# Near chunks first in a unit, shifted by ScalarE; far maxima as one negated instruction per tile

**Profile.** How to read it: one execution, slowest core, us unless ns; L and a number is a source line. 1 busy time by engine, 2 the same in 40 slices (tenths; PEclk the granted TensorE clock), 3 DMA queues, 4 the chain that set the end, 5 groups by cost and what they waited for, 6 DMA issues and landing times. The chain is left out here.

```text
span 3234.8 us, 49442 instructions
## 1 busy us (share of the span) xinstructions
PE 3019.9 (93%) x11698; PEld 1818.2 (56%) x11698; DVE 2829.6 (87%) x5565; ACT 1787.4 (55%) x3734; POOL 704.1 (22%) x1160
## 2 busy tenths in 40 slices
PE   4599999999999999999999999999999999599998
PEld 3355555555556555555555555555555555255554
DVE  5499999999999999999999999999999999366666
ACT  1366656666666565656666656565666665233332
POOL 0022212222222122222222222122222222133333
PEclk8799999999999999999999999999999999799999
DMA  3422222222222222222222222222222210144452
GB/s 124 126 69 64 64 64 64 64 64 64 64 64 64 64 64 64 64 64 63 50 62 62 64 64 64 64 64 64 64 64 62 62 41 16 42 107 105 109 108 61
DMA packets 187265, 221.69 MB, mean 69 GB/s; under 512 B 21144, under 2 KB 123680, under 8 KB 182432
## 3 DMA queue, kind: packets, MB, share of 16 engines
q1 hardware_dynamic: 185504, 215.49, 26.5%
q0 software_dynamic: 1536, 4.20, 0.3%
HBM read 93.25 MB, written 25.69 MB: 37 GB/s over the span
## 5 line engine op out<-in xcount | busy, mean ns | idle before, releaser
L361 PE MATMUL n_pO<-n_pr,n_va 128*65 128x512 f32 x2048 | 1060.0, 599 | 75.3 <-ACT n_pr L431 50.2
L431 ACT ACTIVATE n_pr<-n_pT 128x512 f32<-128x512 f32 x1024 | 595.8, 596 | 449.5 <-PE n_pT L347 291.1
L343 PE MATMUL n_pT<-n_qs,n_ks 128*128 128x512 f32 x1536 | 776.9, 587 | 0.0
L446 POOL TENSOR_TENSOR n_wX<-n_T,n_C 128x192 f32<-128x192 f32 x512 | 290.8, 568 | 1886.8 <-DVE n_T L483 1461.5
L324 PE MATMUL n_pS<-n_ks,n_qs 128*128 128x512 f32 x2048 | 595.1, 413 | 26.7 <-DVE n_fmax L476 15.3
L343 PEld LDWEIGHTS n_pT<-n_qs,n_ks 128*128 128x128 f32 x1536 | 288.8, 190 | 391.3 <-issue 382.2
L500 DVE COPY_PREDICATED n_X<-n_low_bits,n_X 128x752 f32<-128x752 uint8 (+2 forms) x384 | 435.9, 1135 | 18.7
L361 PEld LDWEIGHTS n_pO<-n_pr,n_va 128*65 128x65 f32 x2048 | 255.8, 136 | 323.7 <-issue 118.4
L324 PEld LDWEIGHTS n_pS<-n_ks,n_qs 128*128 128x128 f32 x2048 | 361.5, 190 | 119.8 <-issue 61.1
L500 DVE COPY_PREDICATED n_X<-n_high_bits,n_X 128x640 f32<-128x640 uint8 (+2 forms) x384 | 390.4, 1017 | 0.9 <-ACT n_X L399 0.6
L473 DVE TENSOR_REDUCE n_fmax<-n_pS 128x1 f32<-128x512 f32 x512 | 346.3, 676 | 14.7 <-PE n_pS L324 14.7
(11 more groups left out here) (135 smaller groups left out, 3845.7 us busy)
## 6 DMA issues: line engine op xcount, KB each, us to landing
n_hTb<-hT_scratch SPq DMA_DIRECT2D x32, 1024.0 KB, 4.9
n_ks<-n_hi SPq DMA_DIRECT2D x256, 128.0 KB, 2.4
n_ks<-n_lo SPq DMA_DIRECT2D x256, 128.0 KB, 2.4
n_qs<-n_hi SPq DMA_DIRECT2D x128, 128.0 KB, 2.3
n_qs<-n_lo SPq DMA_DIRECT2D x128, 128.0 KB, 2.4
attnT_scratch<-n_oraw SPq DMA_DIRECT2D x128, 128.0 KB
aT<-attnT_scratch SPq DMA_DIRECT2D x32, 512.0 KB, 4.6
rc<-recip_scratch SPq DMA_DIRECT2D x64, 256.0 KB, 8.6
```

Source lines behind the costliest of these rows:

```text
L343: pe.matmul(bank[:, 0:IW], ks[:, c * 128:(c + 1) * 128], m.qs[pp][h][:, part * IW:(part + 1) * IW], start=(j == 0), stop=False)
L361: pe.matmul(m.pO[0:DH + 1, 0:IW], m.va[pp][:, c, h, :], m.pr[c % RING][:, 0:IW], start=(c == 0), stop=(c == CHUNKS - 1)).then_inc(pv_done, 1)
L431: act.activation(m.pr[c % RING][:, 0:IW], m.pT[c % 2][:, 0:IW], ACT.Exp).then_inc(exp_done, 1)
L446: gp.tensor_tensor(wX[:, t, 0:W], T[:, t, :], C[:, t, 0:W], ALU.subtract).then_inc(w_made, 1)
```

**Timings so far.**

- time, median of 3 runs: 3231.22 us
- the profiled execution: own time, span: 3236.45 us, 3234.8 us
- busy in the span: PE 93%, DVE 87%, ACT 55%, POOL 22%
- busy from 1000 to 2000 us: PE 972.39, DVE 951.35, ACT 617.22, POOL 211.86 us
- granted TensorE clock there: 1.00

**Task.**

```python
sim = jnp.einsum('bid,bjd->bij', q, k) * scale
G = jax.nn.sigmoid(sim)                                   # in _cope
P = jnp.flip(jnp.cumsum(jnp.flip(G, -1), -1), -1)
P = jnp.minimum(P, T_MAX - 1)                             # T_MAX = 64
E = jnp.einsum('bnc,ct->bnt', q, pos_emb)
w = P - jnp.floor(P)
bias = w * take(E, ceil(P)) + (1 - w) * take(E, floor(P))
attn = softmax(sim + bias, axis=-1)
out = jnp.einsum('bij,bjd->bid', attn, v)
```

**Change tried.** Each unit's chunks are taken with the two near ones first. Ahead of their transposes ScalarE adds the negated row maximum to zs in place, tile by tile, so that these chunks need no matmul with rb. The far maximum becomes one instruction over 832 columns, negated, and the merge of its two halves goes. The maximum is kept negated from there on, so the constant beside rb is 1 and not -1. GpSimd's waits on the moves are grouped by tile.

```diff
@@ pe_logits
-        if c < FCH:
+        if c < NCH:
+            if c == 0:
+                pe.wait_ge(z_shifted, g + 1)
+            for t in range(NB):
+                last = pe.transpose(bank[:, t * 128:(t + 1) * 128], zs[s % 4][:, t, c * 128:(c + 1) * 128], ident[:, :])
+        else:
             for j, ks in enumerate(m.ks[pp][h]):
-                pe.matmul(bank[:, 0:IW], ks[:, c * 128:(c + 1) * 128], m.qs[pp][h][:, part * IW:(part + 1) * IW],
-                          start=(j == 0), stop=False)
-            if c == 0:
+                pe.matmul(bank[:, 0:IW], ks[:, (c - NCH) * 128:(c - NCH + 1) * 128],
+                          m.qs[pp][h][:, part * IW:(part + 1) * IW], start=(j == 0), stop=False)
+            if c == NCH:
                 pe.wait_ge(row_set, g + 1)
             last = pe.matmul(bank[:, 0:IW], m.onesR[:, :], m.rb[:, :], start=False, stop=True)
-        else:
-            pe.matmul(bank[:, 0:IW], m.onesR[:, :], m.rb[:, :], start=True, stop=False)
-            for t in range(NB):
-                last = pe.matmul(bank[:, t * 128:(t + 1) * 128], zs[s % 4][:, t, (c - FCH) * 128:(c - FCH + 1) * 128],
-                                 ident[:, :], is_transpose=True, start=False, stop=(t == NB - 1))
@@ new on ScalarE
+    def act_shift(act, g, s, tiles):
+        act.wait_ge(row_top, g + 1)
+        for t in tiles:
+            last = act.activation(zs[s % 4][:, t, :], zs[s % 4][:, t, :], ACT.Identity, bias=m.top[:, t:t + 1])
+        if NB - 1 in tiles:
+            last.then_inc(z_shifted, 1)
@@ pool_fractions
         if t >= 2:
-            gp.wait_ge(moved, 6 * g + 2 * t - 3)
+            gp.wait_ge(moved, 6 * g + 2 * (t - 1))
         gp.tensor_tensor(wX[:, t, 0:W], T[:, t, :], C[:, t, 0:W], ALU.subtract).then_inc(w_made, 1)
-        if t >= 2:
-            gp.wait_ge(moved, 6 * g + 2 * t - 2)
@@ dve_top
-        if 0 in halves:
-            dve.wait_ge(S_ready, g * NB + t + 1)
-            dve.reduce_max(m.fmax[s % 2][:, t:t + 1], sl[:, 0:512], AX)
-        if 1 in halves:
-            dve.wait_ge(S_read, g * NB + t + 1)
-            dve.reduce_max(m.fmax[s % 2][:, NB + t:NB + t + 1], sl[:, 512:FAR], AX).then_inc(S_max, 1)
+        dve.wait_ge(S_ready, g * NB + t + 1)
+        dve.wait_ge(S_read, g * NB + t + 1)
+        dve.reduce_max(m.fmax[s % 2][:, t:t + 1], m.pS[(s * NB + t) % 2][:, 0:FAR], AX, negate=True).then_inc(S_max, 1)
@@ dve_far_top (gone), dve_row_top
-        dve.tensor_tensor(m.top[:, :], fmax[:, 0:NB], fmax[:, NB:2 * NB], ALU.max).then_inc(far_top, 1)
-        dve.tensor_tensor(nf[:, :, 0], m.top[:, :], m.zmax[:, :], ALU.max).then_inc(nf_hi, 1)
-        dve.tensor_tensor(m.top[:, :], m.top[:, :], m.zmax[:, :], ALU.max).then_inc(row_top, 1)
+        dve.scalar_tensor_tensor(m.top[:, :], m.zmax[:, :], -1.0, fmax[:, :], ALU.mult, ALU.min).then_inc(row_top, 1)
+        dve.scalar_tensor_tensor(nf[:, :, 0], m.zmax[:, :], -1.0, fmax[:, :], ALU.mult, ALU.min).then_inc(nf_hi, 1)
@@ ScalarE's slot
             exp(5)
+            if after:
+                act_shift(act, *after, (0, 1))
             exp(6)
+            if after:
+                act_shift(act, *after, (2, 3))
             scores(2)
@@ VectorE's slot
             move(5)
-            top(2, 0)
             move(4)
-            top(2, 1)
+            top(2)
             move(3)
-            top(3, 0)
             move(2)
-            top(3, 1)
+            top(3)
             move(1)
             move(0)
```

More of the change, by code:

```diff
@@ L217, in near_attention @@
     FAR = N - W
-    FCH = (N - ZW) // 128
+    NCH = ZW // 128
     EX = ZW - W
@@ L228, in near_attention @@
     bias_ready, logits_summed = sem("bias_ready"), sem("logits_summed")
-    far_top, row_top, nf_hi, nf_ready = sem("far_top"), sem("row_top"), sem("nf_hi"), sem("nf_ready")
+    row_top, nf_hi, nf_ready, z_shifted = sem("row_top"), sem("nf_hi"), sem("nf_ready"), sem("z_shifted")
     row_mm, row_set = sem("row_mm"), sem("row_set")
@@ L252, in near_attention @@
              for part, bits in ((m.high_bits, (3, 4, 5)), (m.low_bits, (0, 1, 2))) for byte, bit in enumerate(bits)}
+    key_chunk = [(c + CHUNKS - NCH) % CHUNKS for c in range(CHUNKS)]
     def place(s):
@@ L360, in pe_values @@
         pe.wait_ge(exp_done, g * CHUNKS + c + 1)
-        pe.matmul(m.pO[0:DH + 1, 0:IW], m.va[pp][:, c, h, :], m.pr[c % RING][:, 0:IW], start=(c == 0),
+        pe.matmul(m.pO[0:DH + 1, 0:IW], m.va[pp][:, key_chunk[c], h, :], m.pr[c % RING][:, 0:IW], start=(c == 0),
                   stop=(c == CHUNKS - 1)).then_inc(pv_done, 1)
@@ L368, in act_scores @@
             ge(act, C_ready, 2 * (g - 1))
-            ge(act, logits_ready, (g - 3) * CHUNKS)
+            ge(act, logits_ready, (g - 4) * CHUNKS + NCH)
         act.wait_ge(S_ready, g * NB + t + 1)
@@ L466, in dve_covered, with dve_top @@
         dve.tensor_tensor(consts["most"][:, :], consts["most"][:, :], C[:, :, 0], ALU.max).then_inc(covered, 1)
-    def dve_top(dve, g, s, t, halves=(0, 1)):
-        sl = m.pS[(s * NB + t) % 2]
-        if 0 in halves:
-            dve.wait_ge(S_ready, g * NB + t + 1)
-            dve.reduce_max(m.fmax[s % 2][:, t:t + 1], sl[:, 0:512], AX)
-        if 1 in halves:
-            dve.wait_ge(S_read, g * NB + t + 1)
-            dve.reduce_max(m.fmax[s % 2][:, NB + t:NB + t + 1], sl[:, 512:FAR], AX).then_inc(S_max, 1)
+    def dve_top(dve, g, s, t):
+        dve.wait_ge(S_ready, g * NB + t + 1)
+        dve.wait_ge(S_read, g * NB + t + 1)
+        dve.reduce_max(m.fmax[s % 2][:, t:t + 1], m.pS[(s * NB + t) % 2][:, 0:FAR], AX, negate=True).then_inc(S_max, 1)
     def dve_guard(dve, g):
@@ L540, in dve_row_top @@
     def dve_row_top(dve, g, s):
-        nf = m.nf[s % 2]
+        nf, fmax = m.nf[s % 2], m.fmax[s % 2]
+        dve.wait_ge(S_max, NB * (g + 1))
         dve.wait_ge(logits_summed, g + 1)
-        dve.wait_ge(far_top, g + 1)
+        ge(dve, z_shifted, g)
         ge(dve, row_mm, g - 1)
-        dve.tensor_tensor(nf[:, :, 0], m.top[:, :], m.zmax[:, :], ALU.max).then_inc(nf_hi, 1)
-        dve.tensor_tensor(m.top[:, :], m.top[:, :], m.zmax[:, :], ALU.max).then_inc(row_top, 1)
+        dve.scalar_tensor_tensor(m.top[:, :], m.zmax[:, :], -1.0, fmax[:, :], ALU.mult, ALU.min).then_inc(row_top, 1)
+        dve.scalar_tensor_tensor(nf[:, :, 0], m.zmax[:, :], -1.0, fmax[:, :], ALU.mult, ALU.min).then_inc(nf_hi, 1)
+        dve.wait_ge(row_top, g + 1)
         dve.wait_ge(nf_hi, g + 1)
-        dve.wait_ge(row_top, g + 1)
         dve.tensor_tensor(nf[:, :, 32], m.top[:, :], nf[:, :, 0].bitcast(FP32), ALU.subtract).then_inc(nf_ready, 1)
@@ L697, in low, with top @@
                     dve_low(dve, pj[0], pj[2][k])
-            def top(t, *halves):
+            def top(t):
                 if front:
-                    dve_top(dve, *front, t, halves or (0, 1))
+                    dve_top(dve, *front, t)
             def move(bit):
@@ L712, in slot @@
                 dve_covered(dve, mid[0])
-                dve_far_top(dve, *mid)
                 dve_guard(dve, mid[0])
@@ L788, in __init__ @@
         self.zs = [sb(f"zs{i}", [128, N]) for i in range(4)]
-        self.fmax, self.top, self.zmax = two("fmax", [128, 8]), sb("top", [128, 4]), sb("zmax", [128, 4])
+        self.fmax, self.top, self.zmax = two("fmax", [128, 4]), sb("top", [128, 4]), sb("zmax", [128, 4])
         self.pr = [sb(f"pr{i}", [128, 512]) for i in range(RING)]
@@ L863, in _ @@
             link(dve.tensor_copy(m.identR[:, :], consts["ident"][:, :]))
-            link(dve.tensor_scalar(m.onesR[:, :], consts["ident"][:, :], 0.0, -1.0, ALU.mult, ALU.add))
+            link(dve.tensor_scalar(m.onesR[:, :], consts["ident"][:, :], 0.0, 1.0, ALU.mult, ALU.add))
             link(dve.tensor_scalar(m.nf[0][:, :, :], consts["ident"][:, :].unsqueeze(1).broadcast_to([128, 4, 128]), 0.0, None, ALU.mult))
```

**Estimate beforehand.** VectorE was taken to set the pace of the loop. Saving 45 to 50 us on it, less 20 to 25 us of new waits for ScalarE's copy, gave about 25 us: 3206 us, range 3172 to 3236.

**After the run.** New time over old: 1.0084, so slower.

The changed kernel takes 3259.01 us (median of 4 runs, 3257.99 to 3259.98) against 3231.94 us for the kernel before on the same chip (4 runs): ratio 1.0084, 95% interval 1.0066 to 1.0101. It is 27 us slower, 0.21 us in each of the 128 units. The profiled execution took 3259.45 us, its span is 3257.8 us.

A forecast was written before the change was run, and what follows sets the result against it.

The forecast's parts named there:

- VectorE sets the pace: In the loop of 128 units, VectorE's idle time was put down to itself or issue, none to TensorE or ScalarE.
- relief of TensorE buys little: Row matmul ahead of the transposes goes: perhaps 0.46 us a unit, off the pace-setting path, so little gain.
- The saving by fewer instructions: On VectorE, single far maxima and no merge: some 0.35 to 0.4 us a unit, 45 to 50 us in all.
- The new wait of the third maximum for ScalarE's copy: 0.5 us or more in units without a lo subtraction, near zero in others; on average 0.15 to 0.2 us.
- ScalarE's part: Four added shifts of 256 columns before the third tile's scores, about 0.3 us each, 1.1 to 1.4 us together.
- The way to slower that was forecast: Third maximum waits 0.7 us in every unit: 90 us against 45 saved, 3276 us; chance of slower 0.13.
- The step that failed: At the third maximum, VectorE was taken to be ready at about 1525.0, the copy to end at about 1525.5.

The follow-up runs named there:

- the low bits: The changed kernel with the instruction that makes the low bits moved from ahead of the first two moves to between them: 3247.70 us, ratio 1.0041.

**Why the prediction was wrong.**

The forecast was 25 us faster; the kernel became 27 us slower.

- That VectorE sets the pace and that relief of TensorE buys little held. TensorE's busy time from 1000 to 2000 us fell from 972 to 940 us and the kernel still got slower; with VectorE's and GpSimd's parts put back as before, which keeps that relief, it took 3227.51 us, 6 us less than before.
- The saving by fewer instructions was sized well: 0.24 us a unit forecast for the four maxima and 0.25 measured, 0.16 for the merge and 0.14 measured, about 49 us over 128 units.
- The new wait of the third maximum for ScalarE's copy came where it was forecast, in the units without a lo subtraction (12 of 48), but smaller than the 0.15 to 0.2 us a unit taken: 2.4 us of idle in 48 units, 0.05 a unit; with the lost overlap the second move's time to the next start rose by 0.09. ScalarE's part was taken too low, 1.1 to 1.4 us for the four shifts: two of them in a row took 0.91 us listed, about 1.6 us for the four from start to start. The way to slower that was forecast, a wait of 0.7 us in every unit, isn't what came.
- **The step that failed** is the one that let VectorE arrive earlier "with the first half-maximum gone from between its two moves". It took the removal of that instruction for time won and gave its sum no term for two moves with nothing between them, a bare pair. Each move reads and writes what the move ahead wrote, and the program lets it wait for that move: in a bare pair it started 0.15 us after the listed end of the one ahead (1516.27 against 1515.21 + 0.91). An independent maximum between them started about 0.1 us before that end, and the second move then had nothing left to wait for. With the maxima gone from two such places, the first and third move hold VectorE 0.27 and 0.26 us longer, 0.53 us a unit, more than the 0.43 that the fewer instructions, the merge and the row top save. **This is the main cause**: with that order alone (and GpSimd's waits to match), and every instruction of before, the kernel took 3270.95 us, 37 us more than before, and with the halves back between the moves in the changed kernel, and GpSimd's waits as before, all the loss was gone (3227.51 us).
- A second cost had no term in the sum: GpSimd starts its pairs when the guard is done and takes as long as ever, while VectorE, done sooner with the first two maxima, meets them over 0.42 us in the lo subtraction, and not over 0.28 as before. That cost 0.10 us a unit there, and the bits 0.05 (0.03 of it in the high bits, which meet GpSimd in the units without a lo subtraction; the cause of the other 0.02 stays open). With most of GpSimd's second pair left out, in three of four units, the kernel took 3239.84 us, 19 us less than the changed one; as this takes away the meeting of before as well, it shows that the meeting costs time, and how much of the 19 us is new is read from the traces alone.

Together: savings of 0.43 and small ones of 0.06 elsewhere, against 0.53 for the bare pairs, 0.15 for lo and bits, 0.09 for the second move with the copy's wait, and 0.11 less among the other moves, which meet GpSimd less (third 0.085 and fourth 0.05 shorter, fifth and sixth 0.02 longer). The sum is 0.17 us a unit; the two profiled executions differ by 0.18, 23 us in all, and the medians by 27 us.

The page "VectorE: DVE Perf Modes" of the Trainium skill, section "The DRAIN you can't avoid", says that eight copies took the same time with a semaphore after each as with one after the last, so that the semaphore costs nothing extra, and its section "Rules for kernel authors" advises to cut the number of instructions rather than semaphores. For moves of which each waits for the one before, this case's trace disagrees: 0.15 us of idle and some 0.1 us of lost overlap at each bare pair, and fewer instructions in this order took longer. The measurement decides.

**What to carry to other kernels.**

On an engine that sets the pace, ask of every instruction that is to be merged or moved what stood on either side of it: between two dependent instructions it hides their hand-over, and only what it costs above that (here about 0.26 us) is won when it leaves. A filler taken from elsewhere may have been hiding something there, as the low bits did (11 us won of some 32), so look for the wait that opens where it was. When one engine gets ahead, check which instructions of another it now meets.

**What the runs showed of the hardware that had not been expected.**

- A VectorE move that waits for the move just ahead started 0.15 us after that one's listed end, and an independent maximum behind a move 0.1 us before it; the difference, some 0.26 us, is what a bare pair costs.
- The lo subtraction, with both inputs in SBUF, took 0.97 us where it overlapped GpSimd's subtraction by 0.42 us, 0.83 us where it did by 0.28 us, and 0.68 us where it did not. The page "SBUF — State Buffer" of the Trainium skill, section "SBUF: two separate sides", says that VectorE with two SBUF inputs and GpSimd lock a shared pair of ports against each other. The trace agrees that the later one is held up, by 0.29 us at the overlap of 0.42 us.
- ScalarE's shift of 256 columns in place took 506 ns in the mean (two in a row 0.91 us), more than the 383 ns of the copy of the same width before the change.
